# Four strip buffers instead of two in a state-space filter followed by an adapter product

## The edit

Two more strip buffers are placed at params_at, a region of 8 KB per partition that small setup tensors (both, c_sb, iota_i) used earlier, so that each of the four heads of a pass has its own strip and its own semaphore. The load of a head's strip waits for the use of the strip four heads earlier instead of two, and not at all for the first four heads. All transfers and computations stay.

```diff
@@ -103,6 +103,7 @@
         assert top[0] <= plain_at
         top[0] = wt1_at + 4 * WHALF
         strip = [place(f"strip{i}", [L], F32) for i in range(BUFS)]
+        strip += [at(f"strip{BUFS + i}", [L], F32, params_at + 4 * L * i) for i in range(BUFS)]
         t_split = [place(f"t_split{i}", [2, L], F32R) for i in range(BUFS)]
         t_tail = [place(f"t_tail{i}", [TAIL], F32R) for i in range(BUFS)]
         x_tail = [place(f"x_tail{i}", [4, 32], F32) for i in range(UNROLL)]
@@ -188,7 +189,7 @@
 
         x_loaded = [sem(f"x_loaded{i}") for i in range(UNROLL)]
         x_stored = [sem(f"x_stored{i}") for i in range(UNROLL)]
-        strip_loaded = [sem(f"strip_loaded{i}") for i in range(BUFS)]
+        strip_loaded = [sem(f"strip_loaded{i}") for i in range(UNROLL)]
         strip_used = sem("strip_used")
         tail_copied = sem("tail_copied")
         u_turned = sem("u_turned")
@@ -245,10 +246,11 @@
 
             def load_strip(h, s):
 
-                sp.wait_ge(strip_used, h + 1)
+                if not isinstance(h, int) or h >= UNROLL:
+                    sp.wait_ge(strip_used, h - UNROLL + 1)
 
                 toeplitz = bass.AP(kpad_t, h * KROW, [[1, P], [1, L]])
-                sp.dma_start(strip[s % BUFS][:, :], toeplitz).then_inc(strip_loaded[s % BUFS], 16)
+                sp.dma_start(strip[s][:, :], toeplitz).then_inc(strip_loaded[s], 16)
 
             def load_rows(h, s):
                 rows_of_head = x[:, h, :] if isinstance(h, int) else x[:, bass.ds(h, 1), :].rearrange("b o l -> b (o l)")
@@ -452,11 +454,11 @@
                 h = it * UNROLL + s
 
                 act.wait_ge(conv_done, h - BUFS + 1 + FREE)
-                act.wait_ge(strip_loaded[s % BUFS], (it * (UNROLL // BUFS) + s // BUFS + 1) * 16)
+                act.wait_ge(strip_loaded[s], it * 16 + 16)
                 for g in (0, 2):
                     rows, first = slice(32 * g, 32 * g + 32), L - TAIL - 32 * g
-                    nc.scalar.copy(t_tail[s % BUFS][rows, :], strip[s % BUFS][rows, first:first + TAIL][:, ::-1])
-                nc.scalar.copy(t_split[s % BUFS][:, 0, :], strip[s % BUFS][:, ::-1]).then_inc(t_high, 1)
+                    nc.scalar.copy(t_tail[s % BUFS][rows, :], strip[s][rows, first:first + TAIL][:, ::-1])
+                nc.scalar.copy(t_split[s % BUFS][:, 0, :], strip[s][:, ::-1]).then_inc(t_high, 1)
                 act.wait_ge(u_turned, h + 1)
                 nc.scalar.copy(u_split[s % BUFS][:, 0, :, :].rearrange("p c b -> p (c b)"),
                                turned_ps[:, s % BUFS, :]).then_inc(u_high, 1)
@@ -574,7 +576,7 @@
 
         @block.vector
         def _(dve):
-            for free in (strip_used, x1_done, u_low):
+            for free in (x1_done, u_low):
                 dve.sem_inc(free, FREE)
             count = [0]
 
@@ -813,9 +815,9 @@
                 u, t = u_split[s % BUFS], t_split[s % BUFS]
                 dve.wait_ge(t_high, h + 1)
                 rows, first = slice(32, 64), L - TAIL - 32
-                V.tensor_tensor(t_tail[s % BUFS][rows, :], strip[s % BUFS][rows, first:first + TAIL][:, ::-1],
+                V.tensor_tensor(t_tail[s % BUFS][rows, :], strip[s][rows, first:first + TAIL][:, ::-1],
                                 t[rows, 0, 32:32 + TAIL], ALU.subtract)
-                V.tensor_tensor(t[:, 1, :], strip[s % BUFS][:, ::-1], t[:, 0, :], ALU.subtract).then_inc(t_low, 1)
+                V.tensor_tensor(t[:, 1, :], strip[s][:, ::-1], t[:, 0, :], ALU.subtract).then_inc(t_low, 1)
                 dve.wait_ge(t_low, h + 1)
                 V.nop().then_inc(strip_used, 1)
                 dve.wait_ge(u_high, h + 1)
```

## What the kernel has to compute

```python
# stage one: K is [H, L], made from log_dt, C, log_A_real, A_imag
kf = jnp.fft.rfft(K, n=2 * L)
uf = jnp.fft.rfft(x, n=2 * L)
y = jnp.fft.irfft(uf * kf[None], n=2 * L)[..., :L] + x * D[:, None]
mask = (jnp.arange(L)[None, :] < length[:, None]).astype(x.dtype)
x = x + y * mask[:, None, :]
# stage two
w = weight[adapter_ids]
x = x + jnp.einsum('bsi,boi->bso', x, w)
```

## Where the time went without the edit

| what | value |
|---|---|
| time before, median of 3 (lowest to highest) | 1251.82 us (1251.16 to 1252.12) |
| the profiled execution: time / span | 1251.79 us / 1250.1 us |
| PE busy over the span | 1176.2 us (94%) |
| DVE / ACT / POOL busy | 846.8 / 308.6 / 217.4 us |
| first and last load of a strip | 37.3 / 454.7 us |
| strip loads: KB each, median to landing | 512.0 KB, 4.8 us |
| x_in loads: KB each, median to landing | 512.0 KB, 4.6 us |
| x_in stores (x_dram): KB each, median to landing | 512.0 KB, 4.8 us |

### One profiled run, no edit

The page is one execution under the profiler, slowest core; times in us unless marked ns, Lnnn a source line. Parts: engine busy times, 40 slices in busy tenths (PEclk is TensorE's granted clock), DMA queues, the critical chain, the costliest instruction groups (busy, mean ns, idle before and its releaser), DMA issues.

```text
span 1250.1 us, 22898 instructions
## 1 busy us (share of the span) xinstructions
PE 1176.2 (94%) x6156; PEld 1031.1 (82%) x6157; DVE 846.8 (68%) x804; ACT 308.6 (25%) x416; POOL 217.4 (17%) x167
## 2 busy tenths in 40 slices
PE   0699999999999996999999999999999999999996
PEld 0689989999999995888888888888888888888885
DVE  7698578876886575899846785543649929939620
ACT  2353333333333330111111111111111211111110
POOL 3300010000000001222322122222221222222210
PEclk9999999999999998999999999999999999999998
DMA  7277788889888867999956777665657958957522
GB/s 172 70 235 230 242 244 246 268 269 276 260 266 245 260 193 170 196 206 210 216 150 172 195 191 200 150 160 126 178 133 176 220 131 186 205 138 188 132 76 45
DMA packets 154809, 238.36 MB, mean 191 GB/s; under 512 B 14098, under 2 KB 112530, under 8 KB 154770
## 3 DMA queue, kind: packets, MB, share of 16 engines
q1 hardware_dynamic: 90866, 134.60, 42.9%
q10 hardware_dynamic: 63904, 103.31, 28.8%
HBM read 170.46 MB, written 70.03 MB: 192 GB/s over the span
## 4 chain that ended last, share of the span: by engine, by line
PE 78%; DMA 10%; DVE 6%; issue 2%; ACT 1%; ACTq 1%; SPq 0%; DVEq 0%; POOL 0%; POOLq 0%
PE prod_ps L1125 56%; PE prod_ps L1043 19%; DMA x_dram<-x_in 4%; DMA x_in<-in_x_dram 3%; PE turned_ps L1007 3%; DMA raw<-in_L_cond_weight_dram 1%; DMA xn<-x_dram 1%; DVE x_in L837 1%; DVE t_split L818 1%; DVE big L692 1%; ACT t_split L459 1%; DVE u_split L829 0%; DVE big L691 0%; DVE wt L860 0%; ACTq L501 0%
## 5 line engine op out<-in xcount | busy, mean ns | idle before, releaser
L1125 PE MATMUL prod_ps<-wt,u_split 128*128 x3312 | 752.9, 390 | 12.0 <-ACT u_split L518 11.7
L1125 PEld LDWEIGHTS prod_ps<-wt,u_split 128*128 128x128 f32 x3312 | 622.8, 188 | 141.7 <-issue 12.5
L1043 PE MATMUL prod_ps<-t_split,u_split 128*128 128x400 f32 (+6 forms) x2112 | 358.5, 327 | 6.4 <-DVE u_split L829 6.4
L1043 PEld LDWEIGHTS prod_ps<-t_split,u_split 128*128 128x128 f32 x2112 | 341.0, 190 | 17.5 <-issue 5.3
L403 POOL TENSOR_TENSOR u_split<-plain,u_split 128x1024 fp32r<-128x1024 f32 x69 | 171.4, 2483 | 588.9 <-ACT u_split L518 588.9
L525 ACT COPY res<-prod_ps 128x1024 f32<-128x1024 f32 x69 | 70.2, 1017 | 576.1 <-PE prod_ps L1125 510.6
L923 DVE STREAM_TRANSPOSE plain<-xn 128x1024 f32<-128x1024 f32 x69 | 84.8, 1229 | 180.3 <-POOL u_split L403 161.7
L864 DVE TENSOR_TENSOR wt<-raw,wt 128x2048 f32 (+1 forms) x64 | 187.2, 2925 | 9.0 <-DVE wt L860 9.0
L856 DVE STREAM_TRANSPOSE raw<-raw 128x2048 f32<-128x2048 f32 x64 | 148.0, 2312 | 2.2
L837 DVE COPY_PREDICATED x_in<-reach,prod_ps 128x912 f32<-128x912 int32 x64 | 78.5, 1227 | 87.9 <-PE prod_ps L1033 87.8
L860 DVE CAST wt<-raw 128x2048 f32 (+1 forms) x64 | 86.6, 1352 | 41.5 <-issue 40.9
(11 more groups left out here) (165 smaller groups left out, 182.7 us busy)
## 6 DMA issues: line engine op xcount, KB each, us to landing
raw<-in_L_cond_weight_dram SPq DMA_DIRECT2D x256, 256.0 KB, 5.8
xn<-x_dram ACTq DMA_DIRECT2D x138, 256.0 KB, 2.9
out_dram<-res ACTq DMA_DIRECT2D x138, 256.0 KB
x_in<-in_x_dram SPq DMA_DIRECT2D x64, 512.0 KB, 4.6
strip<-kpad_dram SPq DMA_DIRECT2D x64, 512.0 KB, 4.8
x_dram<-x_in ACTq DMA_DIRECT2D x64, 512.0 KB, 4.8
kpad_dram<-kmat SPq DMA_DIRECT2D x4, 64.0 KB, 2.2
c_sb<-in_L_cond_C_dram SPq DMA_DIRECT2D x1, 32.0 KB, 2.2
```

Of the source, the lines that this page charges most:

```text
L1043: ins = T.matmul(acc[:, lo:hi], u[:, lhs, m, :], t[:, rhs, lo - P * m:hi - P * m], start=(m == 0 and (lhs, rhs) == (0, 0)), stop=last, ski ...
L1125: ins = T.matmul(prod_ps[:, s, HALF * half:HALF * half + HALF], u_split[s][:, lhs, c, :], wt[:, bass.ds(at_buf + at_w, HALF)], start=(c == ...
```

## Expected

TensorE was taken to bound the filter stage from 150 us, with at most 8.3 us to win. About 2.5 us, shorter row loads net of longer stores, came off 1251.8 us: 1249.3 us, range 1245.5 to 1254 us.

## Measured

The kernel now needs 1.4% more time.

The kernel with four strip buffers takes 1269.22 us (median of 5 runs, 1267.43 to 1274.64), the kernel before 1251.16 us (median of 5, 1250.5 to 1252.12). The ratio is 1.0138, 95% interval 1.0106 to 1.0170: 18 us slower, where 2.5 us faster was predicted. The profiled execution took 1274.64 us, the slowest of the five.

What follows compares the result with a forecast made beforehand.

Steps and rivals of the forecast that it cites:

- Strips were not waited for, and the row loads would start no earlier: Filter stage: nobody downstream waits for strips, and row loads still wait for stores, so the direct gain is about zero.
- the gain on the row loads: Where TensorE stopped in the filter stage: strips issued sooner should bring row loads from 6.4 us back towards 4.6 us.
- stores longer by "some tenths of a microsecond": Filter stage: the strip now runs beside the store throughout, which can lengthen stores by some tenths of a microsecond.
- its other side: Loop of four heads: stores grow 1 us, row loads do not shrink, a third charged over twelve rounds: 1256 us.

## Afterwards

### Why the prediction was wrong

**The main cause.** Each head's rows of x go through a loop of four heads: two convolutions, the store to DRAM, the load of the rows four heads on into the same buffer, the turning. The wait that the change took away had held each strip's 512 KB back until a while after the previous head's rows had been issued. Without it SyncE sends rows, often a piece of a weight, and the strip in one go, and this more often falls together with a store: two or more of SyncE's transfers were issued close to it for 19 of 48 stores instead of 9. The store then waits longer for its first packet (mean 2.44 us instead of 1.76), and store and row load together take 10.4 us instead of 9.8. TensorE, which had almost no slack there, waits for rows 19.1 us instead of 6.4. That the moment of the strip makes the loss, and not the place of the buffers, was shown by putting back the old wait with all four buffers in place: 1250.98 us, 1.0019 of the kernel before (0.9994 to 1.0044). That it acts through the store was shown in two more ways: with the strips as early as ever but the store written in pieces of 4 KB instead of 1 KB, the store took 5.09 us instead of 5.78 and the kernel 1.0030 of the time before; with the strips issued behind the stores in the stores' own queue it took 0.9948.

**Strips were not waited for, and the row loads would start no earlier: right.** The prediction held that no engine waited for a strip and that SyncE would go on waiting for the stores. The wait for a used strip had been 168.6 us and the wait for a store 151.8 us, and afterwards the first is gone and the second is 353.3 us. Time taken out of a wait that doesn't end last turns up in the next one.

**The failed step: the gain on the row loads, "that ends, which should bring such loads from 6.4 us back towards 4.6 us".** The prediction held that a strip issued late stands just ahead of a row load and lengthens it, and that row loads would be shorter once strips went earlier; the forecast gain of 2.5 us was this gain less the longer stores. The step was taken from one row load on the chain. Over the stage, row loads longer than 5.5 us numbered 8 before and 8 after, and their mean went from 4.69 to 4.88 us (4.62 us when the kernel was profiled again). On the chain they took 5.20 us before and 5.15 after. There was nothing to win. The row load of the changed kernel no longer has its own strip just in front, but the traffic that was there has only been moved.

**The mis-sized term: stores longer by "some tenths of a microsecond".** For the mean of all stores this was right: it rose by 0.38 us, and by 0.65 us when the changed kernel was profiled again. But the mean is not what TensorE waits for. Stores of over 7 us numbered 5 before and 9 after, and on the chain, where the length counts, the mean store grew from 6.46 us (8 stores) to 7.51 us (11 stores).

**The sensitivity.** The prediction had the mechanism as its other side (the loop is as long as four heads of TensorE, so a longer store is a longer round) and priced it at 1256 us. Its condition came true: on the chain the stores grew by 1 us and the row loads did not shrink. Its price was too low. It charged a third of 1 us for each of twelve rounds, 4 us, but TensorE's idle time in the stage grew by 12.1 us (7.3 us when profiled again), and a slower clock came on top. The sum shows why: a round leaves about 10.7 us for store and row load (four heads of TensorE, 25.3 us, less the 14.6 us from the landing of rows to the issue of their store), and what passes 10.7 us added up to 9.8 us before and 23.5 us after. Between two kernels with the same buffers and bytes, 2.3 us of store and row load moved the time by 2%: at a sum of 8.14 us the kernel takes 1241.63 us (0.9948 of the kernel before) and TensorE idles 1.3 us in 315; at 10.4 us it takes 1269.22 us (1.0138). The kernel before stood at the edge of this slope (8.3 us idle in 315): little was to be won and much to be lost, and the range of 1245.5 to 1254 us did not say so.

**The clock, which the prediction left out.** In the kernel before TensorE had run the whole filter stage from 150 us at 2.4 GHz (granted clock 1.00). After the change the mean is 0.97. This is the stretch of the changed kernel around 304 us, where PE had waited 1.83 us for rows and 0.34 us for the copy of their tail (stretch, its length, busy time and instructions of PE, PEld, DVE, ACT, POOL, granted clock, DMA share, GB/s):

```profile
302.00:311.00 9.00, 8.19 (x41) 7.55 (x42) 2.77 (x4) 1.16 (x2) 1.48 (x2) 0.81 0.82 228
```

Part of it runs at 1.2 GHz, and the 33 matmuls of that head's convolution take 7.06 us where 5.32 is usual. Four heads so (7.06, 7.87, 7.04 and 6.50 us in the chain, 7.2 us too much) make up the 7.3 us by which the convolution's busy time grew (358.5 to 365.8 us). The Trainium skill says in "TensorE: Matmul & The Clock Gate", in the section "HAM oscillation — how this bites in real kernels", that waits for DMA can throw the engine back to the lower clock; this trace agrees, as the clock fell behind a wait for rows. The clock adds to the loss and doesn't start it: with the strip held until the store was issued, the convolution's busy time was 358.3 us as in the kernel before, and the kernel still took 1258.77 us, 1.0081 of the kernel before. Nor does it belong to the change alone: with the old wait put back one execution of 1256.87 us had 362.4 us of convolution.

**What stays open.** Whether a store stands in line because descriptors of both queues are made one after the other, or because the DMA engines serve what is already queued first, no run tells. That it goes by the size of what is ahead is supported, not settled: with strips cut to 128 KB the first packet came 2.18 us after the issue with two issues beside it, against 2.97 us. How the 18 us of the medians split between waiting and the clock was not tried either: in the slowest execution (1274.64 us) it was 12.1 us more idle and 10.9 us more busy time, in a fast one (1263.82 us) 7.3 and 4.7 us. And with the strips in ScalarE's queue, no run tells how much came from their place behind the store and how much from their leaving SyncE's queue.

### What to carry to other kernels

A wait that nobody downstream feels can still pace a queue: before removing it, look at what its transfer will then stand beside or in front of, and whether that one is on a loop that closes. Where a store and the next load share a buffer, add up the whole round and compare it with the compute of as many steps; where the two are about equal, as here, a mean of store and load only 0.6 us higher cost 18 us of the kernel, because the long ones set the time. In this kernel the deeper prefetch paid once it went behind the critical transfer in that transfer's own queue: the same four buffers, with the strips in ScalarE's queue behind the stores, gave 1241.63 us, 0.9948 of the kernel before, against 1.0138 for the change as made. Whether two buffers would do as well with the strips there was not tried.

### What the hardware showed

A store of 512 KB in ScalarE's queue moved its first packet 1.21 us (median) after its issue when SyncE's queue had issued nothing near it, 2.97 us with two transfers beside it and 5.11 us with three (two stores). For 3.1 us after one issue with two transfers beside it the packets were all of the other queue, though they kept the 16 engines only 73.8% busy. The Trainium skill has in "DMA: Bandwidth & Descriptors", section "Queues, rings and completion order", that each DMA engine goes round between the queues it has work for, packet by packet. By that rule alone the store would have had its turn after the 1.21 us that it takes with nothing near it; these runs differ for the first microseconds, so an issue in a second queue isn't always served at once.

The same page, under "Rules for kernel authors", holds that spreading DMAs over several issuing engines does nothing for bandwidth. The DMA rate of the stage from 150 to 465 us agrees (256 GB/s with the strips in ScalarE's queue, 254 before; 243 after, where the stage also takes longer), but the kernel's time doesn't follow the rate: which queue a strip is in sets what it delays, and here that was the difference between 0.9948 and 1.0138 of the kernel before.

The size of the packets of the store counts as well. In pieces of 4 KB instead of 1 KB the same 512 KB moved in 2.28 us instead of 2.84 us, with the strips issued by the same rule.
